# Token loads, stores and reloads moved from the SyncE queue to ScalarE in a fused attention and feed-forward kernel

**Trace summary.** How to read it: one execution, slowest core, us unless ns; L and a number is a source line. 1 busy time by engine, 2 the same in 40 slices (tenths; PEclk the granted TensorE clock), 3 DMA queues, 4 the chain that set the end, 5 groups by cost and what they waited for, 6 DMA issues and landing times.

```text
span 2366.4 us, 39146 instructions; the slowest of 8 cores (2352.2 to 2366.4 us)
## 1 busy us (share of the span) xinstructions
PE 2275.5 (96%) x10468; PEld 1019.4 (43%) x10468; DVE 1613.8 (68%) x3582; ACT 1154.4 (49%) x2174; POOL 737.1 (31%) x726
## 2 busy tenths in 40 slices
PE   6999999999999999799999999999998899999997
PEld 3444444444444444344444444444443344444443
DVE  6567777777777766444457878788656677777774
ACT  5545655555555656355554344434443444444432
POOL 1434434334434344534344434444430000000000
PEclk9999999999999999899999999999999999999999
DMA  9769888889999979998998999999876633344332
GB/s 274 202 137 204 199 213 193 204 201 213 197 205 207 195 178 235 199 209 207 216 217 185 223 216 218 225 225 222 171 134 180 151 75 76 82 88 90 76 68 63
DMA packets 731927, 418.39 MB, mean 177 GB/s; under 512 B 651840, under 2 KB 651840, under 8 KB 727232
## 3 DMA queue, kind: packets, MB, share of 16 engines
q1 hardware_dynamic: 714048, 333.56, 65.9%
q0 software_dynamic: 15216, 71.85, 10.9%
q10 hardware_dynamic: 2448, 10.49, 1.1%
HBM read 201.86 MB, written 56.62 MB: 109 GB/s over the span
## 4 chain that ended last, share of the span: by engine, by line
PE 67%; DVE 13%; issue 6%; DMA 5%; ACT 5%; SPq 2%; POOL 1%; DVEq 0%; ACTq 0%; POOLq 0%
PE bank L570 33%; PE bank L555 29%; DMA pt<-pbuf 2%; PE bank L683 2%; DVE s L948 2%; DVE hh L1139 2%; ACT hq L1456 2%; PE bank L672 1%; SPq L1485 1%; PE bank L542 1%; DVE z L1102 1%; DVE osb L1151 1%; PE bank L503 1%; DMA zn_scr<-zn 1%; ACT z L1402 1%
## 5 line engine op out<-in xcount | busy, mean ns | idle before, releaser
L570 PE MATMUL bank<-vr,pt 128*128 128x512 f16 x4096 | 970.2, 380 | 13.7 <-DMA pt<-pbuf 13.4
L570 PEld LDWEIGHTS bank<-vr,pt 128*128 128x128 f16 x4096 | 400.7, 98 | 502.1 <-issue 23.9
L852 DVE SCALAR_TENSOR_TENSOR z<-z,al,bank 128x512 f32<-128x512 f32 x480 | 358.3, 747 | 277.8 <-PE bank L570 271.4
L555 PE MATMUL bank<-kb,qs 128*128 128x512 f16 x2048 | 529.4, 381 | 16.8 <-ACT bank L1344 16.4
L1290 ACT ACTIVATE pbuf<-bank,nb,kcol 128x512 f16<-128x512 f32 x256 | 199.0, 777 | 603.9 <-DVE nb L867 595.0
L402 POOL TENSOR_TENSOR tb<-kb 128x512 f16<-128x512 f16 x128 | 150.2, 1173 | 905.8 <-DMA kb<-vr 893.2
L555 PE MATMUL bank<-tb,qs 128*128 128x512 f16 x1536 | 396.7, 381 | 4.5 <-DVE mh L1032 4.5
L555 PEld LDWEIGHTS bank<-kb,qs 128*128 128x128 f16 x2048 | 201.0, 98 | 262.3 <-issue 24.4
L672 PE MATMUL bank<-w1a,xqt 128*128 128x512 fp8e4 x896 | 220.4, 387 | 21.2 <-DMA xqt<-xqb 10.0
L555 PEld LDWEIGHTS bank<-tb,qs 128*128 128x128 f16 x1536 | 148.9, 98 | 191.7 <-issue 18.6
L1290 ACT ACTIVATE pbuf<-sc,nb,kcol 128x512 f16<-128x512 f32 x256 | 205.4, 802 | 0.0
(11 more groups left out here) (149 smaller groups left out, 2310.6 us busy)
## 6 DMA issues: line engine op xcount, KB each, us to landing
xb<-x_in SPq DMA_DIRECT2D x124, 512.0 KB, 5.4
xn_scr<-vr SPq DMA_DIRECT2D x128, 256.0 KB, 6.1
vr<-xn_scr SPq DMA_DIRECT2D x128, 256.0 KB, 4.1
wstream<-w1t POOLq DMA_DIRECT2D x32, 1024.0 KB, 7.6
wstream<-w2t POOLq DMA_DIRECT2D x32, 1024.0 KB, 6.8
w_scr<-wo SPq DMA_DIRECT2D x32, 256.0 KB, 4.6
z<-x_in SPq DMA_DIRECT2D x16, 512.0 KB, 5.2
y_out<-osb ACTq DMA_DIRECT2D x16, 512.0 KB, 5.3
```

The costliest lines, as they stand in the source:

```text
L555: mm = eng.matmul(out[:], qs[:, p, slot, i, :], src(i), start=(first and i == 0), stop=(i == 3), skip_group_check=True)
L570: mm = eng.matmul(ZB[b][:], pt[:, a, s % 2, kt, :], vt(kap, kt // 4)[:, half * 512:half * 512 + 512], start=(kt == 0), stop=(kt == 7))
L852: eng.scalar_tensor_tensor(out=dst, in0=dst, scalar=al[:, a, s % 2:s % 2 + 1], in1=ZB[b][:], op0=ALU.mult, op1=ALU.add).then_inc(d_z, 1)
```

**Starting point.**

- median of 3 runs: 2370.39 us (2366.05 to 2389.11)
- profiled execution, its own time: 2367.93 us
- its span, slowest core: 2366.4 us (all cores 2352.2 to 2366.4)
- PE busy: 2275.5 us, 96% of the span
- DVE, ACT, POOL busy: 68%, 49%, 31%
- PE busy from 880 to 1100 us: 198.25 of 220 us
- PE busy from 1100 to 1400 us: 295.04 of 300 us
- GpSimd's waits for a key transpose (L402): 893.2 us in 118 waits
- one power on GpSimd (L393), median: 0.69 us
- key transpose `kb<-vr`, issue to landing: 3.8 us median, 17.6 at most
- token load, store, reload, issue to landing: 5.4, 6.1, 4.1 us

**Reference program.**

```python
# x: (1, 16384, 1024) float32
def attn(x):                       # one head of 1024
    q, k, v = x @ Wq.T + bq, x @ Wk.T + bk, x @ Wv.T + bv
    return softmax(q @ k.T / 32) @ v
def bitlinear(x, W, b):            # ternary weights, 8-bit tokens
    w_scale = mean(abs(W))
    Wq = clip(round(W / w_scale), -1, 1) * w_scale
    x_scale = max(abs(x), axis=-1)
    xq = clip(round(x * 127 / x_scale), -128, 127) * x_scale / 127
    return xq @ Wq.T + b
x = x + layernorm(attn(layernorm(x)))
x = x + layernorm(bitlinear(gelu(bitlinear(layernorm(x), W1, b1)), W2, b2))
```

**Change tried.** The token load, the store and the reload are issued by ScalarE, after its third copy of a slot and ahead of the wait for the first exponentials. The reloads signal on four semaphores in place of two. On SyncE, `load_v` goes with the line that set `kap` anew for the rest of the slot.

```diff
-        s_v = [sem(f"s_v{i}") for i in range(2)]
+        s_v = [sem(f"s_v{i}") for i in range(4)]
...
             @block.scalar
...
+                def tokens(kap):
+
+                    eng.wait_ge(a_norm, 2 * kap + 2)
+                    for b in range(2):
+                        if kap + 2 < NKX:
+                            t = token_tile(kap + 2, b)
+                            eng.dma_start(out=xs(kap + 2, b), in_=x_in[t * P:(t + 1) * P, :]
+                                          ).then_inc(x_here(kap + 2)[0], 16)
+                    for b in range(2):
+                        eng.dma_start(out=xn_scr[token_tile(kap, b)],
+                                      in_=vt(kap, b)).then_inc(s_xst[kap % 2], 16)
+
+                def load_v(kap):
+
+                    q = kap % 2
+                    eng.wait_ge(p_pv, pv_done(kap - VR))
+                    if kap - VR < NKX:
+                        eng.wait_ge(s_xst[q], 32 * ((kap - VR) // 2 + 1))
+                    eng.wait_ge(s_xst[q], 32 * ((kap - NKX) // 2 + 1))
+                    for b in range(2):
+                        eng.dma_start(out=vt(kap, b),
+                                      in_=xn_scr[token_tile(kap, b)]).then_inc(s_v[kap % 4], 16)
...
+                    if 8 <= kap < NKX:
+                        tokens(kap)
+                    if NKX <= kap < NK:
+                        load_v(kap)
                     if 62 <= s < 66:
                         factors(s - 62, 0)
...
             @block.sync
...
                     if 8 <= kap < NK and kap % 4 == 0:
                         g = kap // 4
                         if kap >= NKX:
-                            eng.wait_ge(s_v[kap % 2], 32 * ((kap - NKX) // 2 + 1))
+                            eng.wait_ge(s_v[kap % 4], 32 * ((kap - NKX) // 4 + 1))
                         if kap % 4 == 0:
                             eng.wait_ge(p_m4, 4 * (g - 1))
                         turn(kap)
-                    kap = s + 5
-                    if NKX <= kap < NK:
-                        load_v(kap)
...
                     if 8 <= kap < NKX:
                         eng.wait_ge(a_norm, 2 * kap + 2)
-                        if kap + 2 < NKX:
-                            load_x(kap + 2)
-                        store_x(kap)
                     turn_p(s, 0)
                     if 8 <= kap < NK and kap % 4:
                         if kap >= NKX:
-                            eng.wait_ge(s_v[kap % 2], 32 * ((kap - NKX) // 2 + 1))
+                            eng.wait_ge(s_v[kap % 4], 32 * ((kap - NKX) // 4 + 1))
                         turn(kap)
```

More of the change, by code:

```diff
@@ L1492, in store_x @@
                                       in_=vt(kap, b)).then_inc(s_xst[kap % 2], 16)
[L1494 to L1503, removed]
                 def store_zn(p, h):
```

**Forecast.** The prediction took TensorE to set the time before the change, and late key transposes to hold it up after. It summed 2370 + 280 + 60 + 20 - 10 = 2720 us, range 2590 to 2840.

**Outcome.** The edit cost 18.3% of the run time.

The changed kernel took 2807.28 us (median of 4 runs, 2800.09 to 2812.18) against 2369.09 us for the kernel before, a ratio of 1.1826 with a 95% interval of 1.1756 to 1.1896: 438 us slower. The profiled spans are 2798.5 and 2366.4 us.

A forecast was written before the change was run, and what follows sets the result against it.

The forecast's parts named there:

- The ring: Up to slot 57: late key transposes, sums, power, scale, exponentials loop in about 20 us, not 12.95; 280 us lost.
- The first half's sum: Up to slot 57: 7 us lost in each of 40 slots, 280 us.
- Late keys from slot 58 on: From slot 58, every fourth slot needs its last keys at its start: 3.5 us in 17 groups, 60 us.
- Late weight streams: Weight streams issued behind the late operand sums add perhaps 20 us.
- The relief: Around slots 60 to 77, plain transfers leaving SyncE's queue give back perhaps 10 of TensorE's 21.7 us idle.

**Why the prediction was right on the loss, and where its sum was off.**

The main cause is that the last three key transposes of each group came one slot later, because the diff deleted `kap = s + 5` in the SyncE loop together with the reload that stood under it. With that line's effect alone, and every transfer left on SyncE, the kernel took 2806.76 us; the changed kernel took 2807.28. With the line put back and every transfer on ScalarE, the ratio to the kernel before was 1.0166 in place of 1.1826.

- **The ring, right in its turn, wrong in how often it turns.** The prediction said: keys land behind the same slot's exponentials, GpSimd's sums and, behind them in its order, the power that scales the next normalisation follow, VectorE and ScalarE wait for it, the next exponentials come late, and a slot in that ring takes about 20 us in place of 12.95, in three slots of every four, 280 us up to slot 57. The ring was there, and a turn of it took 19.8 us. With the power put ahead of the sums it was broken, and slots 2 to 57 fell from 995.2 to 832.3 us on the slowest core. But the ring held TensorE up in two slots of a group, not three.
- **The first half's sum, close partly by luck.** Measured are 267.9 us, 20.6 in each of 13 groups, where three turns of 7 us make 21. The 20.6 are made up otherwise: 9.6 us of waits for the copy that the ring delays (124.5 us in all), 3.5 us of waits for the group's last keys (45.8 us), which the prediction counted only from slot 58 on, 1.0 us of other waits, and 6.5 us in which the same matmuls ran longer (84.9 us). A third turn that didn't come stood in for a key wait and a lower clock that the sum left out.
- **Late keys from slot 58 on, mis-sized.** The prediction took 3.5 us in 17 groups, 60 us, from one time between the issue of a key transpose and GpSimd's first sum of it, 5.45 us, near 400 us. TensorE waited 110.8 us in 17 waits (101.5 to 113.7 on the eight cores), two of them 10.0 and 19.1 us long, at slots 63 and 67. The kernel before already had the longer time: the last key step of a group reached GpSimd 15.7 us after ScalarE's first copy in the first half, and 18.9 us in the second (profiled core, means), 3.3 us later. In the changed kernel issue to use took 5.6 us for these steps in the first half and 7.8 in the second. The row was read from a stretch where it doesn't hold.
- **The clock, left out.** The sum priced waits only. After a wait of some 5 us TensorE's matmuls started 0.43 us apart, in place of 0.216. The same matmuls took 125.7 us longer over slots 2 to 126, at a mean granted clock of 0.90 to 0.94 in place of 0.97 to 1.00; 40.8 us of that stand from slot 58 on.
- **Late weight streams, not confirmed.** Predicted were 20 us. With the weight streams issued ahead of the sums too, slots 58 to 126 were 26 us shorter on cores 0 to 3 and 13 us on cores 4 to 7 than with the power alone ahead. That is of the predicted size, but single executions differ as much. The prediction's total for the second half was 70 us with the relief, and 161.0 were measured.
- **The relief, not there.** The prediction gave 10 us back for a freed SyncE queue. With the key transposes in their old slots the moved transfers cost about 39 us. On top of the late keys the move shows neither gain nor cost in the kernel's time: 2806.76 us without it, in one run, and 2807.28 with it. Why the move costs 39 us stays open; at slot 28 the keys took 8.7 us from issue to use in place of 4.6.

So 2720 us was forecast and 2807.28 measured: the first half 12 us too high, the second 91 us too low.

**What to carry to other kernels.**

A loop variable that is set between two uses is part of the schedule: if a diff deletes the line, work out for each use which iteration it now serves, and what stands between its issue and its first reader. Where a wait is moved into a ring across engines, add up the ring once; if it is longer than the stage, every turn pays the difference, and a short independent instruction placed ahead of long ones on an in-order engine can be what breaks it (here 163 us for the order of one 0.69 us instruction). Count the slots that the ring really holds up: a sum that comes out near the measured one can still be made of the wrong terms. And price a DMA step in the stretch in which it will be used, and the lower clock that follows a recurring gap on TensorE beside the gap itself.

**What the runs showed of the hardware.**

The lower clock after short gaps cost from half as much as the gaps to as much again. With the power put ahead of the sums, slots 2 to 57 had on the slowest core 54.0 us of waits for keys in 13 gaps of at most 5.8 us, and 51.1 us more busy time, at a mean granted clock of 0.94. On cores 0 to 3 of that execution the idle time was 51 to 54 us and the added busy time 51, 52, 29 and 24 us; with the weight streams ahead too, which changes nothing up to slot 57, it was 23 to 28 us beside 48 to 53 us. What sets the cores apart no run shows. In the timeline of the changed kernel four score matmuls took 1.87 us right after the 5.17 us gap at 419.62, against 1.03 us in the kernel before, and the weight loads after them started at 421.28 and 421.71, 0.43 us apart, where the median distance of matmuls is 0.216 us. Those are the two levels, 1.2 and 2.4 GHz. The Trainium skill (TensorE: Matmul & The Clock Gate, section Wait — 56ns, not 53.3ns?) gives 426.7 and 215.7 ns from start to start at 512 columns, and the trace agrees.
